# Row mask of causal attention: from TensorE matmuls into an add-and-maximum instruction on VectorE, with V projected 256 columns wide

**Trace summary.** The page is one execution under the profiler, slowest core; times in us unless marked ns, Lnnn a source line. Parts: engine busy times, 40 slices in busy tenths (PEclk is TensorE's granted clock), DMA queues, the critical chain, the costliest instruction groups (busy, mean ns, idle before and its releaser), DMA issues.

```text
span 2143.4 us, 33876 instructions
## 1 busy us (share of the span) xinstructions
PE 1709.3 (80%) x11692; PEld 870.1 (41%) x11693; DVE 1349.8 (63%) x2155; ACT 872.9 (41%) x1356; POOL 707.0 (33%) x1137
## 2 busy tenths in 40 slices
PE   3338239985491389999899999999999999989997
PEld 1136125542371144444444433333333444444444
DVE  6763346757533246666666788888888666666654
ACT  1112012212120024445454466666666645544444
POOL 3637621211476213333334311111111133333333
PEclk9569669997696669999999999999999999999979
DMA  8214300002243354444443334333444444344420
GB/s 291 92 58 143 93 20 0 0 0 79 77 138 92 52 75 61 61 61 62 55 57 56 55 54 61 51 49 52 61 61 61 61 61 70 64 66 67 66 35 22
DMA packets 101709, 141.50 MB, mean 66 GB/s; under 512 B 21291, under 2 KB 58936, under 8 KB 100544
## 3 DMA queue, kind: packets, MB, share of 16 engines
q1 hardware_dynamic: 88992, 119.34, 31.9%
q0 software_dynamic: 9216, 16.82, 2.9%
q10 hardware_dynamic: 3360, 3.48, 0.5%
HBM read 41.49 MB, written 29.36 MB: 33 GB/s over the span
## 4 chain that ended last, share of the span: by engine, by line
PE 37%; SPq 8%; issue 8%; DMA 5%; DVE 4%; ACT 3%; DVEq 2%; POOL 1%; POOLq 0%; ACTq 0%
PE pb L1270 8%; PE pb L1344 8%; PE pb L1386 7%; SPq L1153 6%; PE pb L1286 4%; PE pb L1325 4%; DMA qst<-shift 3%; ACT probs L1197 3%; SPq L1172 2%; PE pb L1309 2%; DVE neg_max L1416 1%; PE pb L1292 1%; DVEq L1429 1%; PE pb L1364 1%; DMA qst<-lo 1%
## 5 line engine op out<-in xcount | busy, mean ns | idle before, releaser
L1416 DVE TENSOR_REDUCE neg_max<-pb 128x2 f32<-128x1024 f32 (+3 forms) x768 | 729.0, 950 | 404.6 <-PE pb L1292 326.0
L1197 ACT ACTIVATE probs<-pb 128x1024 f32<-128x1024 f32 (+3 forms) x768 | 619.3, 809 | 504.9 <-PE pb L1270 501.6
L1095 POOL TENSOR_SCALAR_AFFINE_SELECT probs<-probs 128x256 f32<-128x256 f32 x512 | 207.8, 406 | 573.8 <-ACT probs L1197 571.3
L1270 PE MATMUL pb<-qst,kst 50*128 50x512 f32 (+3 forms) x1536 | 343.5, 445 | 21.5 <-DMA qst<-shift 12.3
L1386 PE MATMUL pb<-probs,v_aug 128*32 128x512 f32 (+3 forms) x3072 | 332.1, 505 | 0.9 <-POOL probs L1095 0.8
L1270 PEld LDWEIGHTS pb<-qst,kst 50*128 50x128 f32 x1536 | 145.1, 186 | 447.3 <-issue 252.2
L1286 PE MATMUL pb<-kst,qst 48*128 48x512 f32 (+3 forms) x1536 | 283.0, 365 | 3.1 <-ACT probs L1197 2.6
L1344 PE MATMUL pb<-xnT,wcau 128*128 128x512 f32 x256 | 152.3, 681 | 38.0 <-DVE lo L1447 36.4
L1286 PEld LDWEIGHTS pb<-kst,qst 48*128 48x128 f32 x1536 | 150.3, 192 | 29.0 <-ACT probs L1197 14.2
L380 POOL DMA_INDIRECT work<-xn_dram,work x128 | 128.4, 1003 | 50.0 <-issue 32.1
L687 PE MATMUL pb<-arena,work 128*128 x512 | 140.2, 400 | 0.3
(11 more groups left out here) (188 smaller groups left out, 1974.0 us busy)
## 6 DMA issues: line engine op xcount, KB each, us to landing
qst<-hi SPq DMA_DIRECT2D x192, 128.0 KB, 4.2
kst<-hi SPq DMA_DIRECT2D x192, 128.0 KB, 5.3
slots_dram<-work SPq DMA_DIRECT2D x128, 128.0 KB
qst<-lo SPq DMA_DIRECT2D x96, 128.0 KB, 5.1
kst<-lo SPq DMA_DIRECT2D x96, 128.0 KB, 6.1
xn_dram<-work SPq DMA_DIRECT2D x16, 512.0 KB, 3.3
arena<-in_ffn_masks SPq DMA_DIRECT2D x8, 1024.0 KB, 7.2
qst<-shift SPq DMA_DIRECT2D x384, 4.0 KB
```

The source lines that it names most:

```text
L1095: pool.affine_select(out=diagonal, in_=diagonal, compare_op=ALU.is_ge, fill=0.0, base=0, pattern=[[0, 2], [1, P]], channel_multiplier=-1). ...
L1197: act.activation(probs[:, u % TPB, 2 * n:2 * n + 2, 0:width], pb[:, bank:bank + 2, 0:width], ACT.Exp, scale=HD ** -0.5).then_inc(unit_exp, 1)
L1270: last = pe.matmul(pb[:, bank + par, 0:T - q0], kst[rows, b % 2, 2 * g + n, s * P:(s + 1) * P], qst[rows, b % 2, 2 * g + n, q0:T], start=T ...
L1416: dve.tensor_reduce(neg_max[:, g, :, r % 8], pb[:, bank:bank + 2, 0:width], AX_X, ALU.max, negate=True).then_inc(row_read, 1)
```

**Starting point.**

| | before |
|---|---|
| median time | 2146.36 us |
| profiled execution, its own time | 2145.09 us |
| span of the profiled execution | 2143.4 us |
| PE busy | 1709.3 us (80%) |
| VectorE (DVE) busy | 1349.8 us (63%) |
| ScalarE (ACT) busy | 872.9 us (41%) |
| GpSimd (POOL) busy | 707.0 us (33%) |
| L1292, mask matmuls on PE | 2048, 137.5 us busy |
| L1416, row maxima on DVE | 768, 729.0 us busy |
| L1309, V projection on PE, causal weights | 512, 76.9 us busy |
| first and last start of the copy of a batch's transposed input (L1236, 24 of them) | 725.2 and 2006.0 us |

**Task.**

```python
scores = q @ k.T / sqrt(16)                      # per batch of 512 tokens and head: 512 x 512
scores = where(tril, scores, finfo.min)          # the two causal layers only
attn   = softmax(scores, axis=-1)                # needs the maximum of each row
y      = (attn @ v) @ w_out                      # v = norm(x) @ w_v, 256 columns
x      = x + (0.5 if causal else 1.0) * y
```

**Patch.** The mask matmuls are gone from TensorE. For a causal row tile VectorE first reduces the columns before the diagonal block (none for the first tile), both heads in one instruction; then, one instruction for each head, it adds a 128x128 f32 mask from SBUF to the diagonal block in PSUM, writes the sum back to PSUM and takes the maximum of it in the same instruction. After each eight rows it merges the two sets of maxima with four small instructions, and TensorE's transpose of the maxima waits for that. Maxima are no longer negated by VectorE; ScalarE does it with a scale of -1 when it copies the transposed maxima. V is projected with 256 columns for one token tile at a time, so that each half of the work is two token tiles with all heads, and the PV matmuls wait for it accordingly.

```diff
                         for par in range(2):
                             rows = slice(par * HALF, par * HALF + ROWS)
                             last = pe.matmul(pb[:, bank + par, 0:width], qst[rows, b % 2, j, t * P:(t + 1) * P],
-                                             kst[rows, b % 2, j, 0:width], start=True, stop=not causal(b))
-                        if causal(b):
-                            for half, first in ((0, 0), (1, HALF)):
-                                for par in range(2):
-                                    rows = slice(par * HALF, (par + 1) * HALF)
-                                    last = pe.matmul(pb[:, bank + par, t * P + first:(t + 1) * P], ident2[rows, half, :],
-                                                     mask2[rows, half, first:P], start=False, stop=half == 1)
+                                             kst[rows, b % 2, j, 0:width], start=True, stop=True)
                         last.then_inc(row_psum, 1)
...
-                            for t in (2 * part, 2 * part + 1):
-                                for k in range(KC):
-                                    last = pe.matmul(pb[:, 7, t * P:(t + 1) * P], xnT2[:, b % 2, k, t * P:(t + 1) * P],
-                                                     w[:, k, 2, half * P:(half + 1) * P],
-                                                     start=(k == 0), stop=(k == KC - 1))
+                            t = 2 * half + part
+                            for k in range(KC):
+                                last = pe.matmul(pb[:, 7, part * C:(part + 1) * C], xnT2[:, b % 2, k, t * P:(t + 1) * P],
+                                                 w[:, k, 2, :], start=(k == 0), stop=(k == KC - 1))
...
-                            pe.wait_ge(row_read, 2 * STEPS * b + 8 * (g + 1))
-                            pe.transpose(pb[0:H, bank, 0:P], neg_max[:, g, :, :].rearrange("p a n -> p (a n)"),
+                            if causal(b):
+                                pe.wait_ge(max_ready, NG * causal_before(b) + g + 1)
+                            else:
+                                pe.wait_ge(row_read, 2 * STEPS * b + 8 * (g + 1))
+                            pe.transpose(pb[0:H, bank, 0:P], row_max[:, g, :, :].rearrange("p a n -> p (a n)"),
                                          ident[:, :]).then_inc(max_psum, 1)
...
-                            if g % 2 == 0:
-                                pe.wait_ge(v_ready, 2 * b + g // 2 + 1)
+                        if g == 0 and s % 2 == 0:
+                            pe.wait_ge(v_ready, 2 * b + s // 2 + 1)
...
-                        width = P * (t + 1) if causal(b) else T
                         bank = ring_banks("row", step, n)
-                        dve.tensor_reduce(neg_max[:, g, :, r % 8], pb[:, bank:bank + 2, 0:width], AX_X, ALU.max,
-                                          negate=True).then_inc(row_read, 1)
+                        if not causal(b):
+                            last = dve.tensor_reduce(row_max[:, g, :, r % 8], pb[:, bank:bank + 2, :], AX_X, ALU.max)
+                        else:
+                            if t > 0:
+                                dve.tensor_reduce(before_max[:, g, :, r % 8], pb[:, bank:bank + 2, 0:t * P], AX_X,
+                                                  ALU.max)
+                            for par in range(2):
+                                block = pb[:, bank + par, t * P:(t + 1) * P]
+                                last = dve.tensor_tensor_reduce(block, block, mask_ts[:, :], 1.0, LOWEST, ALU.add,
+                                                                ALU.max, block_max[:, g, par, r % 8:r % 8 + 1])
+                        last.then_inc(row_read, 1)
+                        if causal(b) and r % 8 == 7:
+
+                            if b > 0:
+                                dve.wait_ge(max_psum, NG * (b - 1) + g + 1)
+                            dve.drain()
+                            for j2 in range(2):
+                                dve.tensor_copy(row_max[:, g, :, 4 * j2], block_max[:, g, :, 4 * j2])
+                                at = slice(4 * j2 + 1, 4 * j2 + 4)
+                                last = dve.tensor_tensor(row_max[:, g, :, at], before_max[:, g, :, at],
+                                                         block_max[:, g, :, at], ALU.max)
+                            last.then_inc(max_ready, 1)
```

More of the change, by code:

```diff
@@ L16 @@
 F32 = mybir.dt.float32
+BF16 = mybir.dt.bfloat16
 I32 = mybir.dt.int32
@@ L34 @@
 MASKED = -1.0e30
+LOWEST = -3.0e38
 F32R = mybir.dt.float32r
-BF16 = mybir.dt.bfloat16
 HALF = 64
@@ L961, in causal, with causal_before @@
                 return causal_layers[b // NBATCH]
-            def masked_before(b):
-                return 2 * STEPS * sum(causal(n) for n in range(b))
+            def causal_before(b):
+                return sum(causal(n) for n in range(b))
             def batch_at(step, at):
@@ L1038, in attention @@
                 xnT2 = own("xnT2", [P, 2, KC, T])
-                neg_max = own("neg_max", [P, NG, 2, 2 * TPB])
+                row_max = own("row_max", [P, NG, 2, 2 * TPB])
+                before_max = own("before_max", [P, NG, 2, 2 * TPB])
+                block_max = own("block_max", [P, NG, 2, 2 * TPB])
+                mask_ts = own("mask_ts", [P, P])
                 shift = own("shift", [H, NG, 2, P], F32R)
@@ L1043, in attention @@
                 neg_mean = own("neg_mean", [P, TPB])
-                ident2 = own("ident2", [P, 2, P], BF16)
-                mask2 = own("mask2", [P, 2, P], BF16)
-                bias_rows = own("bias_rows", [P, KC, P])
+                bias_rows = mixed[:, 0:KC * P].rearrange("p (n m) -> p n m", n=KC)
                 bias_x = own("bias_x", [P, C])
@@ L1053, in attention @@
                 p_psum, hi_ready, lo_ready = sem("p_psum"), sem("hi_ready"), sem("lo_ready")
+                max_ready = sem("max_ready")
                 stacked = [sem(f"stacked{c}") for c in range(KC)]
@@ L1063, in attention @@
                 block = bc.enter_context(nc.Block())
-                def biased_before(b):
-                    return sum(not causal(n) for n in range(b))
                 @block.gpsimd
@@ L1071, in _ @@
                     pool.memset(v_aug[:, :, :, HD:SLOT], 1.0).then_inc(aug_set, 1)
-                    pool.memset(ident2[:, :, :], 0.0)
-                    pool.memset(mask2[:, :, :], 0.0)
+                    pool.memset(mask_ts[:, :], 0.0)
                     pool.drain()
-                    for par in range(2):
-                        rows = slice(par * HALF, (par + 1) * HALF)
[L1077 to L1084, removed]
+                    pool.affine_select(out=mask_ts[:, :], in_=mask_ts[:, :], compare_op=ALU.is_ge, fill=MASKED, base=0,
+                                       pattern=[[-1, P]], channel_multiplier=1).then_inc(tables_set, 1)
                     for n in range(KC):
@@ L1205, in _ @@
                             act.wait_ge(v_psum, 2 * b + half + 1)
-                            act.activation(v_aug[:, :, half * 8:(half + 1) * 8, 0:HD],
-                                           pb[:, 7, :].rearrange("p (s h d) -> p s h d", s=TPB, h=8),
+                            act.activation(v_aug[:, 2 * half:2 * half + 2, :, 0:HD],
+                                           pb[:, 7, :].rearrange("p (s h d) -> p s h d", s=2, h=H),
                                            ACT.Copy).then_inc(v_ready, 1)
@@ L1228, in _ @@
                             bank = ring_banks("max", b, g)
-                            act.activation(shift[:, g, 0, :], pb[0:H, bank, 0:P], ACT.Copy)
-                            act.activation(shift_full[:, g, :], pb[0:H, bank, 0:P], ACT.Copy).then_inc(max_read, 1)
+                            act.activation(shift[:, g, 0, :], pb[0:H, bank, 0:P], ACT.Copy, scale=-1.0)
+                            act.activation(shift_full[:, g, :], pb[0:H, bank, 0:P], ACT.Copy,
+                                           scale=-1.0).then_inc(max_read, 1)
                         b = batch_at(step, -25)
@@ L1244, in _ @@
                     last.then_inc(bias_psum, 1)
-                    pe.wait_ge(tables_set, 1)
                     pe.wait_ge(aug_set, 2)
@@ L1373, in values @@
                         if causal(b):
-                            pe.wait_ge(masked, masked_before(b) + 2 * (TPB * g + s + 1))
+                            pe.wait_ge(masked, 2 * (STEPS * causal_before(b) + TPB * g + s + 1))
                         else:
@@ L1401, in _ @@
                     dve.memset(kst[:, 1, :, :].bitcast(F32), 1.0).then_inc(aug_set, 1)
+                    dve.wait_ge(tables_set, 1)
                     dve.wait_ge(bias_psum, 1)
@@ L1409, in row @@
                         g, t = r // 8, r % TPB
-                        if r % 8 == 0 and b > 0:
+                        if r % 8 == 0 and b > 0 and not causal(b):
                             dve.wait_ge(max_psum, NG * (b - 1) + g + 1)
```

(7 more changed lines are left out.)

**After the run.** Slower: a run takes 3.0% more time than it did.

The kernel with the change took 2216.06 us (median of 4 runs, 2195.1 to 2219.95) against 2147.21 us before: a ratio of 1.0297, 95% interval 1.0243 to 1.0351. It is slower by about 69 us. The profiled execution is the slowest of the four.

What follows compares the result with a forecast made beforehand. TensorE was taken to bound the kernel. Causal batches falling from about 54 to about 50 us give 16 x 4, 64 us, plus 6 to 8 us from V in the full layer: 2074 us, 8 times in 10 between 2032 and 2125.

Steps and rivals of the forecast that it cites:

- the gain: Work removed from TensorE: if all of it showed, a causal batch falls to about 47 us, the kernel to about 2027 us.
- The loss: TensorE waiting for VectorE's row reads: about 50 us expected per causal batch instead of the about 47 TensorE would allow.
- Removed work on TensorE: Causal row products: four mask matmuls take 0.19 us of a row's order, 32 rows, so 6.1 us per causal batch.
- The clock: TensorE in a causal stretch: taken as busy 44.92 of 50 us at full clock, with no change of clock forecast.
- The V projection: Half as many weight loads save roughly 0.2 us, four times per batch: 0.9 us per batch in all 24.
- VectorE's added time: Causal batch: 64 instructions, 16.6 us, plus some 2 for merges, less 9.7; VectorE rises from 36 to about 45 us.
- What that time does: VectorE's work comes in bursts, so TensorE waits for row reads; about 50 us expected per causal batch.
- the ring of bank pairs: PSUM space for row products: with only three bank pairs, TensorE would wait for VectorE to read rows.
- The batch it started from: Kernel before the change: by record counts a causal batch takes about 54 us, a full one about 59.
- The strongest way to a slower kernel: Add-and-maximum costs 0.4 us or more; VectorE bounds causal batches at 54 to 56 us, about 2160 us; slower overall 0.09.

**Why the prediction was wrong.**

The main cause of the measured loss (2216.06 us against 2147.21, ratio 1.0297) is VectorE's added row work, the add-and-maximums and above all the merges of maxima, standing ahead of the low part: the step in which VectorE empties PSUM bank 7 of a projection, and for which TensorE's next projection waits. With TensorE's mask matmuls kept and only that work added, the kernel took 2185.77 us (ratio 1.0220), against 2143.01 (1.0010) without it. When the low part was moved ahead of the second row of its step, the changed kernel fell to 2129.17 us (0.9956); the same move without VectorE's added work and with the mask matmuls kept gave 2102.36 us (0.9796), so that in the better order the change still costs 1.6% where it cost 2.9%. What should have paid for it, the removed mask matmuls, paid nothing: without any mask and with VectorE's old rows the kernel took 2148.74 us (1.0022).

The forecast of 2074 us was a sum: 7 us a causal batch gained on TensorE (about 98 us in 16 for the masks and 14 for V), 6 to 8 us gained from V in the full layer, and about 3 us a causal batch, 48 in all, lost to waits for VectorE. The step that failed is the gain. Taking the masks away gave nothing: the time rose by 6 us with VectorE's old rows and by 16 to 30 us with its added work, and V's width gave nothing either. The loss was sized well, 42.8 us (2185.77 less 2143.01) for 48, but by luck, as the waits that made it were others than those forecast.

Point by point:

- Removed work on TensorE, predicted 6.1 us per causal batch (0.19 us for the masks of a row, 32 rows). This term was mis-sized: 0.19 us is the masks' own slot. With the mask matmuls, a row product over 384 columns and its masks occupied TensorE's order from 1003.73 to 1004.16 us, 0.43 us; without them the same product took 13.33 to 13.64, 0.31 us. The net is 0.12 us a row (0.11 for 512 columns), an estimated 3.8 us a batch, as the masks started at 1003.97, before the row product's record ended. The first of these was read with V wide and VectorE's rows as before:

```profile
1003.73 0.39 PE L1286 MATMUL pb<-kst,qst 48*128 48x384 f32 x2
1003.97 0.26 PE L1292 MATMUL pb<-mask,ident 64*128 64x128 bf16 x4
1004.16 1.13 PE L1343 MATMUL pb<-xnT,wcau 128*128 128x512 f32 x2
```

  and the second in the kernel with no mask:

```profile
1013.33 0.39 PE L1277 MATMUL pb<-kst,qst 48*128 48x384 f32 x2
1013.64 1.12 PE L1328 MATMUL pb<-xnT,wcau 128*128 128x512 f32 x2
```

  Its quickest causal batches took 53.5 and 54.2 us (873.6 to 927.1, and 1159.4 to 1213.6) against 55.9 before, so about 2 us of that appeared.
- The clock, which the prediction left at full without a word. Before the change it was 1.00 from 850 to 2050 us, which leaves out only the first batches and the end. With the mask matmuls gone and nothing added it was 0.90 in 950 to 1150 us, and the mean batch 57.2 us (873.6 to 1159.4, five batches), longer than before; this is from the slowest of ten executions, 9 us over their median, so that a batch of the median execution is about half a microsecond shorter. Single batches took 53.5 us at a clock of 1.00 and 60.5 at 0.86. With the mask matmuls back and VectorE's work added the clock was 1.00 again, although TensorE then waited longer. Read as a share, 0.90 means a fifth of the time at 1.2 GHz.
- The V projection, predicted to gain 0.9 us per batch in all 24, from 0.2 us a quarter for which no row was given. It gained next to nothing: a quarter of it took 1.06 us for 1.09, and V alone gave a ratio of 1.0010 (0.9980 to 1.0041). Half as many weight loads shortened it by 0.03 us.
- VectorE's added time, predicted to take it from 36 to 45 us per causal batch. About right: with both masks, those on TensorE and on VectorE, it was busy 150.50 us of 200, which at 58.4 us a batch is 44 us. An add-and-maximum took 0.23 us in sequence, accumulator read included, for an estimated 0.26.
- What that time does. The size came out about right and the mechanism did not. The prediction let TensorE wait for row reads through the ring of bank pairs, and took about 3 us a batch for it; with both masks a causal batch took 58.4 us, 2.5 more than in the kernel before. The waits were for the low parts instead, 17.4 us in 200 with both masks against 8.7 in the kernel before. VectorE at 75% has room on average, but a low part came 0.18 us later behind a row with its add-and-maximums and 0.71 us later where the merge stood ahead of it as well, and TensorE's wait grew from 0.81 to 1.00 us and from 0.54 to 1.26. The prediction counted the merges as some 2 us of VectorE's time and gave their place no cost.
- The batch it started from. It put a causal batch of the kernel before at about 54 us; the starts of the copies give 55.9. Only differences enter its sum, so the forecast time is not off by this.
- The strongest way to a slower kernel was given as a dearer instruction, 0.4 us or more, and VectorE as the bound. The side was right and the reason was not: the instruction was cheaper than estimated.

How much of the loss is the clock's is less certain. It lies in the step from 2185.77 us, with the mask matmuls kept beside VectorE's added work, to 2216.06 without them. The two were timed apart, each against its own runs of the kernel before, and the intervals 1.0149 to 1.0291 and 1.0243 to 1.0351 overlap; by the ratios the step is 0.8% (about 16 us). That taking the mask matmuls away does not make the kernel faster is seen three times: ratios of 1.0022 for 1.0010 with VectorE's old rows, which is within the noise, 0.9956 for 0.9893 with the low part first, 1.0297 for 1.0220 in the order as changed.

What exactly makes the clock fall stays open. With no mask, one fall came after TensorE had waited 1.51 us for a DMA. In the changed kernel the clock was 1.00 from 1003.2 to 1006.6 us, in which TensorE waited 0.99 us for a low part, and 0.50 from 1006.6 to 1010.0. With both masks there were waits up to 1.5 us, and up to 1.8 with the low part first, and no fall in 950 to 1150 us; with the low part first and VectorE's old rows the clock was 0.97 with the mask matmuls there, after a wait of up to 2.3 us. So waits and missing mask matmuls may well act together: over whole executions the clock was 0.88 to 0.89 without mask matmuls and with VectorE's old rows, 0.87 to 0.88 with its added rows, and 0.88 to 0.89 again with these when the low part went first. No run added other work to TensorE in their place.

**What to carry to other kernels.**

When work moves to an engine that has time left on average, look at what stands behind it in that engine's order and who waits for that: here moving one short block ahead was worth 3.3%, more than the whole change cost. The same move was worth 2.1% without VectorE's added work, so judge the change in both orders: here it is slower in either. Small instructions count by their place too; four short merges held a low part up for 0.5 us. Price a removed matmul by the distance from the start of the one before to the start of the one after, with and without it, and not by its own slot. And where TensorE is the bound, ask what it loses with the work that is taken away: a batch that is 2 us shorter at full clock was longer in the mean at a clock of 0.90.

**What was not expected of the hardware.**

Cheap bf16 matmuls, 0.12 us a row net, went with a granted clock of 1.00 in 950 to 1150 us, against 0.90 without them (VectorE's old rows) and 0.89 (VectorE's added rows), and removing 2048 of them moved the time by +0.1% (1.0022 against 1.0010). With the low part first the clock was 0.97 with them and VectorE's old rows, so they do not hold it in every order. At the low level TensorE did not come back at once under load: it had work nearly throughout 970 to 982 us and stayed at 0.50. Two add-and-maximums of 128 columns on VectorE, each with an accumulator read, followed one another 0.21 to 0.25 us apart, though their records read 0.29 to 0.33 us and 0.14 us.
